# Mixer: v projected a second time with permuted columns, and the rotation's two products taken from PSUM on VectorE

### Which function is being tuned?

```python
def _rope(v, N, d_head, dtype):
    half = d_head // 2
    ...
    v1, v2 = (v[..., :half], v[..., half:])
    return jnp.concatenate([v1 * cos - v2 * sin, v1 * sin + v2 * cos], axis=-1)
...
fused = xc @ in_proj_w
dt_raw, v, gate_raw = jnp.split(fused, 3, axis=-1)
...
v_rot = _rope(v.reshape(B, N, H, d_head), N, d_head, x.dtype).reshape(B, N, D)
v_in = (v_rot * dt).astype(jnp.float32)
```

### Which lines change?

The input projection gets a fourth group of 256 columns: those of v again, with the two halves of every head of 16 exchanged. TensorE projects v, then this second set ("turned"), through the same two banks. VectorE multiplies the two blocks of v by cosine and the two of turned by sine as it drains the banks. The copies on ScalarE, the shuffle and the two products on GpSimd are gone; the sum and the product with dt stay on GpSimd.

```diff
-    w_in = cut.take(KD, 3 * D)
+    w_in = cut.take(KD, 4 * D)
...
-    cos, sin = spread(table("cos"), 1, KD), spread(table("sin"), 1, KD)
+    cos, sin = table("cos"), table("sin")
...
-    proj = banks("project", 2, [f"{n}{k}" for n in ("dt", "v", "gate") for k in range(KD)])
+    proj = banks("project", 2, [f"{n}{k}" for n in ("dt", "v", "turned", "gate") for k in range(KD)])
...
                 if first(s, 0):
                     mix_weights()
 
+            def rotate_sum():
                 rot_chain.begin(s)
                 pool.wait_ge(swap_ready.sem, swap_ready.upto(s))
-                rot_chain.link(nc.gpsimd.tensor_tensor(val, val, cos, ALU.mult))
-                rot_chain.link(nc.gpsimd.tensor_tensor(val_swap, val_swap, sin, ALU.mult))
-
-            def rotate_sum():
                 rot_chain.link(nc.gpsimd.tensor_tensor(val, val, val_swap, ALU.add))
...
-            def values():
-
-                act.wait_ge(v_ready.sem, v_ready.upto(s, 0))
-                for k in range(KD):
-                    ps = proj.read(act, s, f"v{k}")
-                    proj.drain(nc.scalar.copy(val[:, k], ps[:]), f"v{k}")
...
-            return {"project": values, "convolve": softplus, "end": gates}
+            return {"convolve": softplus, "end": gates}
...
-            def swap():
-                for k in range(KD):
-                    proj.taken(dve, s, f"v{k}")
-
-                nc.vector.memset(spare, 0.0)
-                nc.vector.stream_shuffle(val_swap.rearrange("p k t -> p (k t)"), val.rearrange("p k t -> p (k t)"),
-                                         [i ^ (L1_HD // 2) for i in range(32)]).then_inc(swap_ready.sem, 1)
-
-            return {"turn": dt_in, "convolve": swap}
+            def rotate():
+                if first(s, 0):
+                    dve.wait_ge(ready, 16 * LOADS)
+
+                dve.wait_ge(v_ready.sem, v_ready.upto(s, 0))
+                for name, factors, out in (("v", cos, val), ("turned", sin, val_swap)):
+                    for k in range(KD):
+                        ps = proj.read(dve, s, f"{name}{k}")
+                        proj.drain(nc.vector.tensor_tensor(out[:, k], ps[:], factors, ALU.mult), f"{name}{k}")
+                for k in range(KD):
+                    proj.taken(dve, s, f"turned{k}")
+                dve.sem_inc(swap_ready.sem, 1)
+
+            return {"turn": dt_in, "convolve": rotate}
...
                 project("v0", 2)
                 project("v1", 3)
+                project("turned0", 6)
+                project("turned1", 7)
...
-        "w_in1": i["L1_attn_in_proj_w"],
+        "w_in1": np.concatenate([i["L1_attn_in_proj_w"],
+                                 np.asarray(i["L1_attn_in_proj_w"])[:, D + (np.arange(D) ^ (L1_HD // 2))]], 1),
```

More of the change, by code:

```diff
@@ L1323, in _ @@
         pool.wait_ge(setup, 2)
-        rot_chain = Chain(pool, sem("pool_rotation_steps"), 3)
+        rot_chain = Chain(pool, sem("pool_rotation_steps"), 1)
         final_chain = Chain(pool, sem("pool_final_steps"), 1)
```

### What does the profiler show before the change?

How to read it: one execution, slowest core, us unless ns; L and a number is a source line. 1 busy time by engine, 2 the same in 40 slices (tenths; PEclk the granted TensorE clock), 3 DMA queues, 4 the chain that set the end, 5 groups by cost and what they waited for, 6 DMA issues and landing times. The chain is left out here.

```text
span 1247.3 us, 17686 instructions
## 1 busy us (share of the span) xinstructions
PE 1013.1 (81%) x5184; PEld 793.3 (64%) x5185; DVE 812.9 (65%) x1852; ACT 546.0 (44%) x775; POOL 526.7 (42%) x497
## 2 busy tenths in 40 slices
PE   2788887979888897989546778788647999999996
PEld 2566665758666675767422344445436889999996
DVE  3556686785868777676458888889742444545554
ACT  2444545444444545344136455555214344444441
POOL 2142626253352726335117758889830222222222
PEclk9778998997889899899768888888667999999998
DMA  6100000000000000000080000000025611111110
GB/s 229 23 1 14 1 14 1 6 11 0 14 0 14 1 6 8 0 14 1 0 274 1 1 0 18 17 17 17 30 71 172 223 61 40 33 34 40 33 33 5
DMA packets 31012, 46.16 MB, mean 37 GB/s; under 512 B 4653, under 2 KB 24750, under 8 KB 30704
## 3 DMA queue, kind: packets, MB, share of 16 engines
q1 hardware_dynamic: 21360, 31.47, 8.7%
q10 hardware_dynamic: 6192, 5.68, 1.9%
q0 software_dynamic: 3408, 8.43, 1.8%
HBM read 34.38 MB, written 11.05 MB: 36 GB/s over the span
## 5 line engine op out<-in xcount | busy, mean ns | idle before, releaser
L933 PE MATMUL l_bank<-l_split 128*128 128x512 f32 (+1 forms) x624 | 151.4, 387 | 9.8 <-DVE l_split L789 7.0
L2063 PE MATMUL moe_hidden<-l_buffers,xres 128*128 128x128 f32 x1248 | 150.1, 280 | 0.6 <-ACT xres L1994 0.6
L2063 PEld LDWEIGHTS moe_hidden<-l_buffers,xres 128*128 128x128 f32 x1248 | 146.8, 197 | 1.1 <-ACT xres L1994 1.0
L2072 PE MATMUL moe_out<-l_buffers 128*128 x624 | 141.0, 379 | 0.0
L933 PEld LDWEIGHTS l_bank<-l_split 128*128 128x128 f32 x624 | 112.3, 209 | 38.8 <-issue 15.4
L2072 PEld LDWEIGHTS moe_out<-l_buffers 128*128 128x128 f32 x624 | 115.6, 190 | 14.2
L742 DVE SCALAR_TENSOR_TENSOR l_buffers<-l_bank,l_buffers 128x511 f32<-128x511 f32 (+2 forms) x120 | 89.0, 748 | 36.7 <-ACT l_buffers L577 33.9
L1762 PE MATMUL l_bank<-l_buffers 128*128 128x512 f32 x192 | 102.2, 683 | 11.5 <-issue 6.2
L2000 ACT ACTIVATE l_buffers<-l_buffers 128x1024 f32<-128x1024 f32 x39 | 41.2, 1057 | 159.3 <-DVE l_buffers L2018 159.3
L1964 POOL TENSOR_TENSOR l_buffers<-l_buffers 128x1 f32<-128x1 f32 x39 | 22.2, 569 | 187.1 <-DVE l_buffers L2034 187.1
L1046 PE MATMUL l_bank<-l_buffers 128*128 128x256 f32 x256 | 76.8, 452 | 18.5 <-ACT l_buffers L624 14.1
(11 more groups left out here) (263 smaller groups left out, 2196.4 us busy)
## 6 DMA issues: line engine op xcount, KB each, us to landing
l_buffers<-in_w SPq DMA_DIRECT2D x16, 1024.0 KB, 6.7
l_buffers<-slots ACTq DMA_DIRECT2D x39, 129.0 KB, 2.2
xres<-in_x SPq DMA_DIRECT2D x1, 3584.0 KB, 18.1
l_buffers<-in_w_in SPq DMA_DIRECT2D x1, 1160.0 KB, 8.4
l_buffers<-in_tables SPq DMA_DIRECT2D x1, 1032.0 KB, 6.6
l_buffers<-l_buffers SPq DMA_DIRECT2D x8, 128.0 KB, 2.2
l_split<-l_own_hi SPq DMA_DIRECT2D x8, 128.0 KB
l_split<-l_own_lo SPq DMA_DIRECT2D x8, 128.0 KB
```

What stands on the lines that cost most here:

```text
L933: ins = mm(ps, a, b, start=(i == 0), stop=(i + 1 == len(pairs)))
L2063: ins = mm(hidden_t[s.par][:, f * P:(f + 1) * P], w1_now[:, s.par, k * FF + f * P:k * FF + (f + 1) * P], x_t[:, s.par, k], start=(k == 0), ...
L2072: ins = mm(outs[s.par][:, 0:D], h_t[:, s.par, f], weights[:, bass.ds(e * EXPERT_COLS + (KD * FF + f * D), D)], start=(f == 0), stop=(f == ...
```

### How long did it take before?

| what | before |
|---|---|
| median of three runs | 1250.33 us |
| the profiled execution's own time | 1249.07 us |
| its span | 1247.3 us |
| PE busy | 1013.1 us (81%) |
| PEld busy | 793.3 us (64%) |
| DVE busy | 812.9 us (65%) |
| ACT busy | 546.0 us (44%) |
| POOL busy | 526.7 us (42%) |
| 660 to 720 us, busy in 60 us: PE, DVE, ACT, POOL | 45.45, 52.84, 32.02, 44.09 |
| 720 to 780 us, the same | 47.22, 52.85, 34.69, 41.02 |
| 780 to 840 us, the same | 46.12, 53.08, 33.81, 48.13 |
| granted TensorE clock in these three stretches | 0.83, 0.86, 0.86 |

### What was predicted before the run?

The mixer's turn was taken as bound by VectorE in a ring with GpSimd. Rotation adds 3.7 to 5.6 us, less 1 us credit: 2.7 to 4.6 per sequence, 21 to 37 for eight; 1277 us forecast, range 1259 to 1293.

### Faster or slower?

Slower: a run takes 0.87% more time than it did.

| | before | changed |
|---|---|---|
| median of 26 runs each, in turn | 1251.13 us (1242.25 to 1258.66) | 1265.51 us (1249.64 to 1280.48) |
| a second set, 7 and 6 runs | 1251.34 us | 1274.25 us |
| the profiled execution | 1249.07 us | 1270.95 us |
| PE, DVE, POOL busy in it | 1013.1, 812.9, 526.7 us | 1035.5, 814.4, 487.2 us |

The changed kernel is slower: the medians differ by 14.4 us, the ratio of the first set is 1.0087 (95% interval 1.0061 to 1.0112), that of the second 1.0183 (1.0123 to 1.0243). The ratios leave out executions more than 1.5% above the fastest of their kernel, so the first lies under the ratio of the medians, 1.0115. The profiled execution is 5.4 us above its kernel's median.

The account below looks back on a forecast made before the run.

Parts of the forecast that it names:

- the one foreseen: At the rotation, v's two full banks make TensorE wait for VectorE, which then waits 3.69 to 5.57 us for the refill.
- The size of that cost: Rotation on VectorE, 5.0 to 6.9 us in place of the shuffle's 1.34: 3.7 to 5.6 us more per sequence.
- the credit for GpSimd's products: Two products of about 2.6 us each leave GpSimd; only the slowed VectorE operation beside them counts, at most 8.3 us.
- a slowed VectorE operation of 128x4: VectorE's short operation beside GpSimd's product, 1.18 us each; its shortening was credited at 1 us per sequence.
- VectorE's wait before the scan: VectorE's scan loses 14.1 us over seven turns to GpSimd's product with dt; only the rival had this loss go.
- The rival ending: Refill hidden, four products cost 11 us more, VectorE's losses of 8.3 and 14.1 go: near 1239 us; faster by over 1%: 0.08.

Follow-up runs that it names:

- second trace: The changed kernel itself, unaltered, run and traced once more: 1274.25 us (6 runs), the traced execution 1266.80 us.

### Why the prediction named the cause and still came out too high

The forecast was 1277 us, 27 us more than before, from 1259 to 1293; measured were 14.4 us more by the medians of 26 runs (1251.13 to 1265.51), and 22.9 us in a later set of six.

**The main cause is the one foreseen: the two PSUM banks of v stay full until VectorE, in its own order, reaches the rotation, and VectorE then waits there for TensorE to refill them.** With v copied out of the banks early by ScalarE, and all else of the change kept but that v is then multiplied from SBUF, the kernel took 1245.74 us and was no slower than before (1246.54 beside it); in its trace the mixer took 298.0 us, in two traces of the changed kernel 326.0 and 319.1. VectorE's waits before the four products, 30.2 us over eight sequences of the changed kernel, are 3.4 us there. TensorE's added work is not the cause: the kernel before with the second projection added and drained at once took 1249.83 us beside 1252.02.

**The size of that cost was right in sum, in part by luck.** Forecast were rotations of 5.0 to 6.9 us in place of 1.34, 30 to 45 us in all. The trace has rotations of 5.2 to 7.9 us from the second sequence to the eighth, 6.5 in the mean. From the kernel before without GpSimd's products (285.4 us of mixer) to the changed one it is 40.6 and 33.7 us: 12.6 for the products on VectorE with v drained early, and 28.0 and 21.1 more with the banks held. But the cost was forecast alike for all eight sequences, and it did not fall so. Up to VectorE's second scan of sums (it makes one per sequence) there is almost none: 51.0 us without GpSimd's products, 50.9 and 52.0 in the two traces of the changed kernel. In the six turns from there to the eighth scan it is 6.9 and 5.6 us a turn, where 3.7 to 5.6 were forecast. Moving the turned products behind the convolution's taps saved little (1261.17 us beside 1252.02 before the change): TensorE still could not begin the refill sooner, and the output product queued behind it.

**The step that failed is the credit for GpSimd's products, put at 8.3 us at most; left out of the kernel before they gave back 21.7 us (1252.02 to 1230.27), 17.6 in the traces' mixer.** The prediction read that GpSimd waits for VectorE's variance, 4.2 us in all, and said that the products end before that point, so only a slowed VectorE operation of 128x4 beside them counted, 1 us in each sequence. From the second to the eighth scan of sums the size came out near: the trace without the products gains 8.7 us there, and the operation falls from 1.18 us to 0.17. It is not the whole of it, as VectorE's wait before the scan, which the forecast left as it was, falls too, from 14.1 to 9.8 us over the mixer. But in the first two turns the output stage has not begun and there is no variance to wait for: VectorE's first comes at 714.8 us, after its second scan at 702.42. There both products stand in the chain from the shuffle to the scan (21.8 us with them in the first turn, 16.9 without), and 9.6 us come from there. The rows of the kernel before, taken from 660 us on, leave out the start of the first turn and mix the second with the full ones, which hid it: from 660 to 720 us not all stages run yet. With 17.6 to 21.7 us of credit in place of 8, the middle of the forecast costs (37 us) leaves 15 to 20 us more than before, between the 14.4 and the 22.9 measured.

The changed kernel shows the same split, whichever of its parts is priced first: up to the second scan it is 9.7 and, in its second trace, 8.6 us faster than before (50.9 and 52.0 against 60.6 us), and from there to the eighth scan 32.4 and 24.7 us slower (216.6 and 208.9 against 184.2). The forecast, 2.7 to 4.6 us more in every sequence, had a loss in the first two turns as well. With GpSimd's two products put back into the changed kernel, with results that nothing reads, the way to the second scan takes 63.5 us, so the credit of the first turns is in the changed kernel too, 11.5 to 12.6 us. Over the full turns no credit shows in it: with the products put back they take 205.7 us, the whole mixer 325.7, and the kernel 1276.57. What the products cost in full turns while the banks are held stays open; the 17.6 to 21.7 us are shown for the kernel before alone.

The rival ending, 11 us faster than before if the refill hid behind other work, did not come even with v drained early, which is as fast as before (1245.74 beside 1246.54 us). What also stays open is the run-to-run spread of the changed kernel (1249.64 to 1280.48 us). VectorE's waits before the four products differ little between its two traces, 30.2 and 30.4 us. Of the 6.9 us between their mixers 6.8 lie in one turn, the last before the eighth scan, where the rotation takes 7.9 us against 5.2 and three short routing operations of VectorE 4.8 against 0.7.

Two statements of the Trainium skill bear on this. "Perfetto Trace Analysis", section Matmuls, advises rotating independent matmul groups through different banks so that the evacuation of one overlaps the next group's matmuls. The traces agree: with the banks freed late TensorE idled 4.03 us ahead of the refill in one turn, freed early it ran sixteen instructions in one go of 8.11 us. "SBUF — State Buffer", section Who interferes with whom, states that of a VectorE operation in a two-port mode and a GpSimd operation the later one blocks fully. The trace of the kernel before agrees: VectorE's 128x4 operation, begun at 779.28 us beside GpSimd's product of 779.14, ended at 781.51, as the product ended at 781.49; without the products it took 0.17 us. In which mode it ran no run shows.

### What carries over to other kernels?

When a PSUM bank is handed to another engine for draining, ask where in that engine's own order the drain stands: a fused read from PSUM saves a copy and can hold the bank, and everything TensorE has queued behind it, until then. With few banks, a cheap early copy on an idle engine may be worth more than the copy it saves. And price removed work in the filling turns of a pipeline apart from the full ones: a wait that shows slack in full turns says nothing of turns in which its releaser has not begun.

### What did the runs show of the hardware?

The refill of the two banks, eight instructions of TensorE, did not always take the same time: 5.40 us in one turn of the changed kernel and 3.71 in another. Rows of these two turns, with the granted clock third from the end: ahead of and during the refill at 773.04, and of that at 846.75:

```profile
769.00:773.00 4.00, 0.01 (x1) 0.00 (x0) 3.62 (x16) 1.93 (x4) 3.39 (x3) 1.00 0.18 66
773.00:778.50 5.50, 5.46 (x10) 2.41 (x11) 1.29 (x3) 3.14 (x3) 5.10 (x5) 0.69 0.14 48
843.40:846.70 3.30, 0.06 (x1) 0.00 (x0) 2.93 (x15) 1.84 (x4) 2.69 (x3) 1.00 0.22 80
846.70:850.40 3.70, 3.65 (x9) 1.73 (x10) 1.28 (x2) 3.24 (x3) 3.30 (x4) 1.00 0.20 71
```

The first, after 4.03 us of idle TensorE, had a granted clock of 0.69, a mean of the two levels, 1.2 and 2.4 GHz: from 774 to 776 us it was 0.50, which is 1.2 GHz, and from 777 us on 1.00 again. It took 5.40 us. The second, after 3.29 us of idle, had 1.00, which is 2.4 GHz, throughout and took 3.71. In a turn of the first kind the refill that VectorE waits for was 1.7 us longer on top of its late start.
